# A reordered opening: the first group's additions and maxima in one run, weight batches spread between flips, and stacks in halves

## The edit

VectorE: the mask of group 0 is made at the head of step -1, before the moments of group 1. In step 0 the edge additions and maxima of graphs 1, 2 and 3 stand in one run; `parameters`, which stood between graphs 1 and 2, comes after the last denominator; weight batches are made in smaller portions between the denominators, and the last of them before the product for `aT`; the moments of group 2 come after the variances of layer 1. VectorE now also rounds batches 11 to 13, which ScalarE did. GpSimd waits for the normalised group 1 ahead of the edge term of graph 1 of group 0. TensorE: graph 0 is flipped before the first tap batches are transposed, and the others are spread between flips and weighings. DMA: the stacks Q and K of group 1 are loaded in halves (two graphs each), as those of group 0 were, and the loads of `xr` and of group 2's `x` are issued after them.

```diff
@@ -367,7 +367,7 @@
-                if starting:
+                if starting or opening:
                     stacks(slice(0, 2 * P), slice(0, 2), qk_first)
@@ -375,6 +375,7 @@
                     sp.dma_start(c2_n, conv2_w).then_inc(ld_c2, 16)
+                if opening:
                     sp.dma_start(xr[:, :, :], x_g[0]).then_inc(xr_in, 16)
@@ -465,6 +466,8 @@
                         count(gp, probT_full, t * (2 * G) + (2 * b + 2) if has(t) else 0)
+                        if b == 1 and isinstance(t, int) and t == -1:
+                            groups(gp, xn1_made, 1)
                         edge(t + 1, b, 1 - q)
@@ -657,8 +660,6 @@
                                          bias=vec[:, V_HH + 2:V_HH + 3]).then_inc(ghn_made, 1)
-                if opening:
-                    setup(FIRST_TAPS + 4, SU)
                 exp(p, 0, range(0, H // 2))
@@ -691,7 +692,7 @@
                     src = ps_setup[n % 2][:, 0:len(bl) * P]
-                    if FIRST_TAPS <= n < FIRST_TAPS + 4:
+                    if n >= FIRST_TAPS:
                         dve.wait_ge(su_full, n + 1)
@@ -832,12 +833,12 @@
                 if starting:
+                    mask(0, 0)
                     moments_1(1, 1)
...
                     normalise_1(1, 1)
-                    mask(0, 0)
                     setup(2, 3)
@@ -847,19 +848,17 @@
                 if opening:
-                    add_edge(t, 1)
-                    row_max(t, 1)
-                    parameters()
+                    for b in range(1, G):
+                        add_edge(t, b)
+                        row_max(t, b)
                     groups(dve, edge_made, t, G)
                     mask(p, 1 - q)
-                    add_edge(t, 2)
-                    row_max(t, 2)
+                    setup(FIRST_TAPS, FIRST_TAPS + 2)
                     denominator(t, 0)
-                    add_edge(t, 3)
-                    row_max(t, 3)
-                    setup(FIRST_TAPS, FIRST_TAPS + 4)
                     denominator(t, 1)
+                    setup(FIRST_TAPS + 2, FIRST_TAPS + 4)
                     denominator(t, 2)
+                    setup(FIRST_TAPS + 4, FIRST_TAPS + 5)
                 elif not starting:
@@ -895,18 +894,17 @@
                 denominator(t, 3)
-                if has(t + 2) and not starting:
+                if opening:
+                    setup(FIRST_TAPS + 5, SU)
+                    parameters()
+                if has(t + 2) and not starting and not opening:
                     moments_1(t + 2, q)
...
                     V_.tensor_tensor(aT[:, :], ps_av, aT[:, :], ALU.mult).then_inc(aT_made, 1)
-                if opening:
-                    setup(FIRST_TAPS + 4, FIRST_TAPS + 5)
                 add_edge(p, 0)
                 row_max(p, 0)
-                if opening:
-                    setup(FIRST_TAPS + 5, FIRST_TAPS + 6)
                 if has(l):
@@ -924,7 +922,7 @@
                 if opening:
-                    setup(FIRST_TAPS + 6, SU)
+                    moments_1(t + 2, q)
                 if has(l):
@@ -1023,8 +1021,8 @@
                             pe.wait_ge(v_made, 1)
-                        if isinstance(g, int) and g == 0:
-                            pe.wait_ge(qk_first, 10 * 16)
+                        if isinstance(g, int) and g < 2:
+                            groups(pe, qk_first, g, 10 * 16)
                         else:
@@ -1209,9 +1207,9 @@
                 scores(t, 3, q)
+                flip(0)
                 if opening:
                     setup(FIRST_TAPS, FIRST_TAPS + 2)
-                flip(0)
                 even_taps(0, 5)
@@ -1231,11 +1229,15 @@
                     transposes(ps_outT, oT).then_inc(outT_full, 1)
+                if opening:
+                    setup(FIRST_TAPS + 2, FIRST_TAPS + 3)
                 weigh(0)
                 weigh(1)
+                if opening:
+                    setup(FIRST_TAPS + 3, FIRST_TAPS + 4)
                 flip(2)
                 if opening:
-                    setup(FIRST_TAPS + 2, FIRST_TAPS + 4)
+                    setup(FIRST_TAPS + 4, FIRST_TAPS + 6)
                 if has(l):
@@ -1254,7 +1256,7 @@
                 if opening:
-                    setup(FIRST_TAPS + 4, FIRST_TAPS + 6)
+                    setup(FIRST_TAPS + 6, SU)
                 weigh(2)
```

## What the kernel has to compute

```python
h = relu(layernorm(x))
# layer 0: attention with 8 heads of 16; edge weights are bias and mask
q, k, v = h @ W_q.T, h @ W_k.T, h @ W_v.T            # split into 8 heads
scores = q k^T / sqrt(16) + adj[i, j] * W_e[head]
attn = softmax(where(adj, scores, -inf))
x = x + (attn v) @ W_o.T
h = relu(layernorm(x))
# layer 1: convolution, message passing, gated unit
c = relu(bn1(conv1d(h, conv1_w)))
c = relu(bn2(conv1d(c, conv2_w, 17 taps)) + h)
s = h @ w_se.T + b_se
A = exp(-|s_i - s_j|^2) * adj
m = A @ relu(h @ w_msg.T + b_msg)
x = x + gru(concat(c, m), h)                         # r, z, n gates of w_ih, w_hh
```

## Baseline

| | before |
|---|---|
| time, median of 3 runs | 610.37 us (606.84 to 610.49) |
| the profiled execution: its time, its span | 612.07 us, 610.3 us |
| busy share of PE, DVE, ACT, POOL | 93%, 71%, 77%, 74% |
| chain that ended last: PE, DVE, POOL, ACT | 88%, 4%, 3%, 2% |
| PE busy, tenths in 40 slices of the span, the first six | 3, 5, 5, 6, 8, 9 |
| granted TensorE clock, tenths, the first six slices | 9, 8, 6, 7, 6, 9 |
| exponentials of group 0 on ScalarE: start of graph 0, end of graph 3 | 27.94 us, 47.18 us |
| edge term of graph 2 of group 0 made on GpSimd | 29.88 us |
| end of the rstd of group 1 on GpSimd | 11.33 us |
| start of step 1 on TensorE (transposes of `adj_t`) | 62.21 us |

### One profiled run, no edit

How to read it: one execution, slowest core, us unless ns; L and a number is a source line. 1 busy time by engine, 2 the same in 40 slices (tenths; PEclk the granted TensorE clock), 3 DMA queues, 4 the chain that set the end, 5 groups by cost and what they waited for, 6 DMA issues and landing times.

```text
span 610.3 us, 14954 instructions
## 1 busy us (share of the span) xinstructions
PE 567.8 (93%) x4922; PEld 509.6 (84%) x4922; DVE 432.5 (71%) x988; ACT 470.7 (77%) x1531; POOL 453.7 (74%) x323
## 2 busy tenths in 40 slices
PE   3556899999999999999999999999999999999994
PEld 2445798989899898989898998989898998989792
DVE  3696558778685858778686858687786858585524
ACT  2475596969797897969697888969697978969421
POOL 5895387978879797979788797979788797962230
PEclk9867699999999999999999999999999999999998
DMA  4992191826446281917355372918264453700000
GB/s 125 266 248 40 57 204 36 205 65 178 93 137 121 104 172 34 220 56 184 74 164 103 124 143 68 208 34 205 63 177 89 140 102 109 153 19 19 1 20 17
DMA packets 53484, 69.85 MB, mean 114 GB/s; under 512 B 4697, under 2 KB 41200, under 8 KB 49488
## 3 DMA queue, kind: packets, MB, share of 16 engines
q1 hardware_dynamic: 53456, 69.50, 46.7%
HBM read 48.32 MB, written 20.97 MB: 114 GB/s over the span
## 4 chain that ended last, share of the span: by engine, by line
PE 88%; DVE 4%; POOL 3%; ACT 2%; issue 2%; DMA 0%; SPq 0%; DVEq 0%; ACTq 0%; POOLq 0%
PE ps L1088 18%; PE ps_t L1135 10%; PE ps_s L1147 6%; PE ps L1098 5%; PE ps_s L1046 4%; PE ps_s L1300 3%; PE ps L1101 3%; PE ps L1202 2%; PE ps_s L1011 2%; PE ps L1221 2%; PE ps L1243 2%; PE ps_s L1267 2%; PE ps_t L1059 2%; PE ps_s L1155 2%; PE ps_s L1156 2%; PE ps_s L1157 2%
## 5 line engine op out<-in xcount | busy, mean ns | idle before, releaser
L553 ACT ACTIVATE prob<-prob,minus_max 128x128 f32<-128x128 f32 x512 | 198.1, 393 | 53.6 <-DVE minus_max L803 53.6
L426 POOL TENSOR_TENSOR prob<-prob,neg 128x1024 f32<-128x1024 f32 x64 | 152.0, 2374 | 5.0
L422 POOL TENSOR_TENSOR prob<-adj_t,we 128x1024 f32<-128x1024 f32 x64 | 121.5, 1898 | 23.0 <-PE ps_t L1135 16.7
L553 ACT ACTIVATION_READ_ACCUMULATOR prob<-prob,minus_max 128x1 f32 x512 | 98.5, 192 | 0.0
L803 DVE TENSOR_REDUCE minus_max<-prob 128x8 f32<-128x1024 f32 x64 | 77.9, 1218 | 1.7
L1135 PE MATMUL ps_t<-ident,prob 128*128 128x128 f32 x512 | 71.1, 284 | 0.0
L565 ACT ACTIVATE probT<-ps_t 128x512 f32<-128x512 f32 x128 | 68.7, 591 | 2.4 <-PE ps_t L1135 2.0
L1135 PEld LDWEIGHTS ps_t<-ident,prob 128*128 128x128 f32 x512 | 58.1, 145 | 5.6 <-issue 3.8
L758 DVE TENSOR_TENSOR prob<-ps_s,prob 128x1024 f32<-128x1024 f32 x48 | 57.6, 1199 | 0.0
L483 POOL TENSOR_TENSOR rstd<-ve,minus_half 128x4 f32<-128x4 f32 x16 | 16.3, 1018 | 49.1 <-DVE ve L925 49.1
L1088 PE MATMUL ps<-pair_hi,w_hi 128*128 128x256 f32 x144 | 45.2, 314 | 0.7 <-DVE late L784 0.7
(11 more groups left out here) (190 smaller groups left out, 1685.9 us busy)
## 6 DMA issues: line engine op xcount, KB each, us to landing
Q<-qk_dram SPq DMA_DIRECT2D x60, 256.0 KB, 4.6
qk_dram<-q_split SPq DMA_DIRECT2D x16, 512.0 KB, 2.8
qk_dram<-k_split SPq DMA_DIRECT2D x16, 512.0 KB, 3.5
K<-qk_dram SPq DMA_DIRECT2D x64, 128.0 KB, 7.7
K<-qk_dram SPq DMA_DIRECT2D x30, 256.0 KB, 7.5
xt<-in_x_dram SPq DMA_DIRECT2D x16, 256.0 KB, 4.8
adj_t<-in_adj_dram SPq DMA_DIRECT2D x16, 256.0 KB, 2.8
xr<-in_x_dram SPq DMA_DIRECT2D x16, 256.0 KB, 2.8
```

Of the source, the lines that this page charges most:

```text
L422: gp.tensor_tensor(prob[:, b], adj_t[:, parity, b].unsqueeze(1).broadcast_to([P, H, P]), we[:, :].unsqueeze(2).broadcast_to([P, H, P]), AL ...
L426: gp.tensor_tensor(prob[:, b], prob[:, b], neg[:, b].unsqueeze(1).broadcast_to([P, H, P]), ALU.add).then_inc(edge_made, 1)
L553: last = nc.scalar.activation(prob[:, b, h], prob[:, b, h], ACT.Exp, bias=minus_max[:, b, h:h + 1], accum_out=sums[:, b, h:h + 1])
```

## On the chip

The kernel now needs 0.82% less time.

The changed kernel takes 604.85 us (median of 10 runs, 602.96 to 606.70), the kernel before 610.35 us in the same rounds (10 runs, 606.81 to 612.08). The ratio is 0.9918, 95% interval 0.9893 to 0.9944, so about 5.0 us or 0.8% less (3.4 to 6.5 us by the interval). The profiled execution took 604.22 us over a span of 602.2 us; against the span of 610.3 us before that is 8.1 us less, more than the timed runs give, and the difference needs its own explanation.

What follows compares the result with a forecast made beforehand. TensorE bounds the kernel from step 1, a VectorE, GpSimd and ScalarE chain the opening; x near 56.1 instead of 59.35 us gives about 3.3 us sooner, passed on: 607.0 us, range 602.5 to 610.8.

Steps and rivals of the forecast that it cites:

- The early terms: Opening, GpSimd: edge terms start about 11.8 us instead of 16.96, so all four are ready near 30.4 us.
- The exponentials: Opening, ScalarE: exponentials run nearly without a gap from 27.9 us; graph 3's end at about 42.5 instead of 47.2.
- What had held them: Opening, VectorE: parameters hold it until 37.1 us, delaying graph 2's edge term, ready at 29.9; the change removes this.
- The parameters in front of `aT`: Before aT: parameters wait for three GpSimd operations, end about 52.9 us; aT near 53.0 instead of 55.56.
- Step 1: After the opening: TensorE is the bound, nothing there changes, and about 3.3 us sooner is passed on.
- its way to a faster time: Parameters find gaps between GpSimd's operations and TensorE's clock rises sooner, up to 8 us; chance 0.19 for over 1% faster.

Runs made afterwards that it cites:

- all eight kernels: The kernel before, the changed kernel and six follow-up variants, each altering one of these two; profiled spans 600.1 to 610.3 us.

## Review

### Why the prediction was right, and where it missed

The forecast was 607.0 us, 3.4 us under the kernel before, most likely within 1%. The measured time is 604.85 us, 5.0 us less by the ratio (interval 3.4 to 6.5 us). Direction and range held. The forecast had worked its size out from the profile, with `x`, the result of the attention that step 1 starts from, 3.3 us earlier there; the profiles have it 5.6 us earlier.

**Main cause.** The opening ends 5.6 us earlier in the profiles: the transposes of the normalised `x` on TensorE start at 58.26 us instead of 63.85. Two parts bring it forward. One is the earlier mask of group 0, which lets GpSimd start the edge terms at 11.96 us instead of 16.96. That edit alone in the kernel before brought the transposes forward by 3.1 us, at the same clock, and the time down to 0.9959 of it (0.9925 to 0.9992); taken out of the changed kernel, it cost 2.4 us there. The other is all that is not VectorE's order at the head: the flip of graph 0 ahead of the tap batches, the spread weight batches, the halved stacks. Without VectorE's new head it brought the transposes forward by 2.95 us and the time to 0.9966 (0.9936 to 0.9996). About 1.5 of these 2.95 us are TensorE's clock: the same products ahead of `aT` (the scaled result of the attention) took 3.72 us in the profile before, at a granted clock of 0.55 to 0.60 from 52 to 56 us, and 2.28 us at 1.00 in the kernel before with the flip of graph 0 alone moved. Against a trace with the higher clock this part is worth 1.5 us, and the whole change 4.1 us (58.26 against 62.37). The flip's place alone is worth nothing in the timed runs (1.0017), and 2.7 us in the trace when the terms are early: ScalarE takes graph 2 behind both the copy of graph 0 and VectorE's maximum, so both have to come forward. Against these two parts stands the new place of the parameters, which costs 2.1 us at the transposes (58.26 against 56.20 with the parameters alone put back).

**The early terms.** Forecast: a start near 11.8 us and all terms by 30.4. Measured 11.96 and 31.13 us; 0.7 us went to a normalisation on VectorE, which took 1.76 us instead of 1.11 beside GpSimd. Right.

**The exponentials.** Forecast: nearly without a gap, ending near 42.5 us instead of 47.2. They ended near 42.0. Right, though the chain of waits then ran through the weight batches and not through the last of them.

**What had held them.** The forecast said that the tiny operations of the parameters, at their old place, held VectorE and with it graph 2, and that the change removes this hold. The hold was there (they ended at 37.1 us), but of the two edits that could remove it the forecast did not say which does, and it is the early terms, not the new place. Without the parameters the wait for all four terms would still have held VectorE until 35.1 us. With the earlier mask alone in the kernel before, the parameters at their old place, VectorE added graph 2's term at 31.67 us instead of 37.45. With the terms early and the parameters put back between graphs 1 and 2 they ended at 31.4 us, and `aT` started at 46.84 us, 3.9 us earlier than in the changed kernel. Their new place is a cost in the traces; the timed runs with the parameters put back (602.25 us, ratio 0.9832 to 0.9926) overlap those of the change in their intervals.

**The parameters in front of `aT`.** Forecast: they wait for three GpSimd operations in turn and end at 52.9 us. This is the term that was mis-sized: they did wait for three, but from 45.97 to 50.8 us. The last weight batch was done at 46.0 us, so the three operations that they met ended at 46.4, 48.8 and 50.6 us. The forecast took the last three of GpSimd's terms for group 1, and the last of them did end near its 52.8 us (at 53.1), but behind the parameters. TensorE had finished the weighing by about 45.7 us, so the hold is real (TensorE idles 5.27 us for `aT`), but it ended 2.1 us earlier than forecast. From `aT` to `x` the forecast had 3.1 us and the trace 2.99. These 2.1 us and the 0.1 are nearly all of the difference between the 3.3 us forecast and the 5.6 us of the profiles. That a part of the 5.6 us is the lower clock of the profile before was no part of the forecast.

**Step 1.** The forecast said that it passes the gain on, and it did: from the message product to the end all eight kernels took 536.9 to 537.2 us. The profiled pair differs by 8.1 us in span, more than the 5.6 us of the opening, because TensorE's clock rose sooner in step 1 of the changed kernel, which is worth 2.6 us; the forecast had such a sooner rise in its way to a faster time. With the 1.5 us ahead of `aT`, about half of the 8.1 us is the clock. The timed medians average over this. Twenty-nine later runs of the kernel before (median 608.60 us) fall into groups near 607.1, 608.5, 610.5 and 612.05 us; the mean granted clock was 0.972 to 0.975 in the first and 0.965 in all five of the last, in which the profiled run (612.07 us) lies. That the groups come from these two stretches is likely and was not shown.

The price of the tiny operations agrees with a rule of the Trainium skill, page "SBUF — State Buffer", section "Who interferes with whom": a VectorE instruction with two inputs in SBUF, or a `tensor_scalar` in a mode that uses both ports, excludes a GpSimd instruction that reads SBUF, and the later of the two blocks fully. By that rule two of VectorE's additions and products on a few elements (`ms`, 128x2, and `ve`, 128x4, two SBUF inputs) and the `tensor_scalar` for the gate bias (`rz_bias`) should stretch, and the remainder of a weight batch (`w_lo`, one input in PSUM) should not. The traces agree: beside GpSimd they took 1.87, 2.04 and 2.32 us, without it 0.15, 0.16 and 0.17 us, and `w_lo` took 0.69 us beside it.

### What to carry to other kernels

Ask of a slow tiny operation on VectorE what GpSimd is doing beside it: here the same six operations of the parameters took 1.9 us where GpSimd stopped soon and 4.9 us on the critical path where it did not. When an operation stands behind several producers, price each edit against the others: the flip of graph 0 was worth 0 or 2.7 us by whether the edge terms were early. Before a profile's difference is credited to an edit, compare stretches with the same instructions at the clock that each was granted; here 2.6 of 8.1 us were the clock in step 1, and about 1.5 more the clock ahead of it.

### What the runs showed of the hardware

An addition of 128x4 elements took 0.16 us in one kernel and 2.04 us in another, where a GpSimd operation ran beside it; it ended within 0.03 us of that operation. Step 1 of the opening took 9.4 us with the granted clock at 0.50 for most of it or 6.8 us with an earlier rise to 1.00, though TensorE had idled 3.82 us ahead of it both in the changed kernel (6.8 us) and in the changed kernel with the tap batches ahead of the flip (9.4 us). On this the Trainium skill, page "TensorE: Matmul & The Clock Gate", section "Part 1: The HAM clock gate", says that the number of matmuls run before the clock rises varies from run to run of one kernel. That the same kernel moves between the two lengths was not traced here.
